# A recurrence whose background products are taken apart into fp32r pieces and laid out anew over the steps

## The chip, the cores and the metric

The kernel runs on one core of a Trainium2 chip. The metric is the device time of one execution in microseconds, the median of several runs. A core has a matrix engine (TensorE, PE; its weight loads are listed as PEld), a vector engine (VectorE, DVE), an activation engine (ScalarE, ACT), a general engine (GpSimd, POOL) and SyncE (SP), which issues transfers. The engines run side by side and wait for each other through semaphores.

## What is computed

A decoder layer with three parts, each on a layer-normalised input and added back. The change lies in the second:

```python
x = x + attn(layernorm(x), ...)                       # 16 sequences x 256 positions x 256 features
x = x + xattn(layernorm(x), ctx, ctx, Wi, bi, Wg, bg, A, Bm, Wo, bo, decay)
x = x + ffn(layernorm(x), ...)                        # shared experts, and 8 routed experts, top 2

def step(carry, xs):                                  # xattn: a scan over 256 positions
    r, state = carry
    qt, kt, vt = xs
    r = decay * r + kt * vt
    inp = (qt * r) @ Wi.T + bi
    gate = sigmoid(inp @ Wg.T + bg)
    blended = gate * state + (1.0 - gate) * inp
    state = tanh(blended @ A.T + inp @ Bm.T)
    return (r, state), state @ Wo.T + bo
```

Only `state` has to go from position to position: `inp`, `gate` and the part of the sum that doesn't hold the state can be had for many positions at once.

## The kernel before

The kernel has three stages, one after the other: attention, the recurrence, and the experts. The change touches `recurrence` alone. It works on slices of 16 positions (T=16) x 16 sequences = 256 columns (W); there are 16 slices (NS). A **turn** n runs the 16 **steps** t=0 to 15 of slice n, and between them, as **background pieces**, work for other slices. Turns -3, -2 and -1 are the **front**: they have no steps and only prepare; turns 16 and 17 finish. The middle turns run in a hardware loop, two per pass.

A step t is a loop over three engines. DVE multiplies gate and state into `blend_hi` (fp16) and `blend_lo` (the remainder; L876, L877, L879). PE multiplies with the parts of `A`: twelve 128x16 products of `blend_hi` and four of `blend_lo` (L1058), onto the sum in `acc`. ACT takes the tanh (L967) and gives the next state, which DVE needs.

Each engine runs its instructions in the order of the code, so a piece that stands behind a step's products on PE must have been issued before the next step's products can be. For slice n+2 these pieces are the input product `ret` x `wi_t` (L1013, four float32 products behind t=4 to 7), ACT's input pass that adds the bias (`inp`, L950, behind t=8), the gate product `inp` x `wg_t` (L1022, four behind t=10 to 13), and ACT's gate tanh (`th`, L959, behind t=14). For slice n+1 they are the sums that don't hold the state, `inp` x `bm_up` and `rest` x `a_half` (L1004, four each). For slice n-1 they are the output product with `wxo_t` (L991, with a bias product, L993) and the transposes of the normalised result (L1040); for slice n-2 the router's scores (L1048, 8 columns); for slice n+3 the transposes of the normalised input (L1031). All products with 256 columns here have float32 operands, but for the bias.

Where each piece stands is written out by hand. For the sums it is this line, step to pieces (0 to 3 with `bm_up`, 4 to 7 with `a_half`):

```python
sums_in = {0: (0,), 2: (1,), 7: (2,), 8: (3,), 9: (4,), 11: (5,), 14: (6,), 15: (7,)}
```

Of the kernel before, what the change touches and what calls it, by code (L numbers as in the profile page):

```python
# [688 lines left out]
def recurrence(nc, sb_, sem_, bank, resid, sums_all, tok3, logits, x2, mhalf, w, cols, ws_parts, ident, ones3, bias_parts):  # L689
# [5 lines left out]
    with ctx:  # L695
# [11 lines left out]
        inp = [sb(f"inp{q}", [P, KB, W]) for q in range(2)]  # L707
        gate = [sb(f"gate{q}", [P, KB, T, B]) for q in range(2)]
        state = [sb(f"state{q}", [P, KB, T, B]) for q in range(2)]
        hbg = sb("hbg", [P, KB])  # L710
        a_half = sb("a_half", [P, KB, E])
# [10 lines left out]
        loaded, cast, rested = sem("span_loaded"), sem("a_cast"), sem("a_rested")  # L722
        stats1, aggr1, ve1_ready, rstd1_ready = sem("in_stats"), sem("in_aggr"), sem("in_ve"), sem("in_rstd")
        xq_ready, xqt_done, ret_ready, inp_done, inp_ready = sem("xq_ready"), sem("xqt_done"), sem("ret_ready"), sem("inp_done"), sem("inp_ready")
        z_done, th_ready, gate_ready, rest_ready, summed = sem("z_done"), sem("th_ready"), sem("gate_ready"), sem("rest_ready"), sem("acc_summed")
# [3 lines left out]
        ws_hi, ws_lo, zeroed, halved = sem("ws_hi_ready"), sem("ws_lo_ready"), sem("state_zeroed"), sem("bias_halved")  # L729
# [36 lines left out]
        with nc.Block() as block:  # L766
# [19 lines left out]
            def _(pool):  # L786
                nc.gpsimd.memset(state[1][:, :, T - 1, :], 0.0).then_inc(zeroed, 1)
                pool.wait_ge(cast, 2)
                nc.gpsimd.tensor_tensor(a_rest[0][:, :, :], a_up[:, :, :], a_part[0][:, :, :], ALU.subtract).then_inc(rested, 1)

                def turn(n, q):
# [13 lines left out]
                    if isinstance(n, int) and n == -LEAD:  # L805
                        pool.wait_ge(cast, 5)
                        nc.gpsimd.tensor_tensor(a_rest[1][:, :, :], a_rest[0][:, :, :], a_part[1][:, :, :], ALU.subtract).then_inc(rested, 1)
# [3 lines left out]
            def _(dve):  # L811
                def rest_part(i, q, h):
                    dve.wait_ge(th_ready, i * 2 + (h + 1))
                    if not isinstance(i, int) or i > 1:
                        dve.wait_ge(summed, i - 1)
                    nc.vector.scalar_tensor_tensor(rest[q][:, h, :], th[:, h, :], -1.0, inp[q][:, h, :], ALU.add, ALU.mult).then_inc(rest_ready, 1)
# [64 lines left out]
                nc.vector.tensor_scalar(hbg[:, :], cols["bg"][:, :], 0.5, None, ALU.mult).then_inc(halved, 1)  # L881
# [35 lines left out]
            def _(act):  # L917
# [4 lines left out]
                nc.scalar.activation(bm_up[:, :, :], w["bm_t"][:, :, :], ACT.Copy, scale=A_UP * UP).then_inc(cast, 1)  # L922
                for i in range(2):
                    act.wait_ge(rested, i + 1)
                    nc.scalar.activation(a_part[i + 1][:, :, :], a_rest[i][:, :, :], ACT.Copy).then_inc(cast, 1)
                act.wait_ge(halved, 1)
                act.wait_ge(zeroed, 1)
                act.sem_inc(tanh_done, 1)

                def turned(i):  # L930
                    act.wait_ge(xft_done, i + 1)
# [12 lines left out]
                def inputs(i, q):  # L944
                    act.wait_ge(inp_done, i + 1)
                    if not isinstance(i, int) or i > 1:
                        act.wait_ge(summed, i - 1)
                    act.sem_inc(waited_act, 1)
                    for n in range(KB):
                        nc.scalar.activation(inp[q][:, n, :], in_i[:, n * W:(n + 1) * W], ACT.Identity, bias=cols["bi"][:, n:n + 1]).then_inc(inp_ready, 1)  # L950

# [9 lines left out]
                def turn(n, q):  # L961
                    for t in range(T):
# [14 lines left out]
                        if t == 8 and here(n + 2):  # L977
                            inputs(n + 2, q)
# [5 lines left out]
            def _(pe):  # L984
# [12 lines left out]
                def sum_up(i, q, piece):  # L997
                    n, k = piece // 2 % 2, piece % 2
                    if piece == 0:
                        pe.wait_ge(inp_ready, i * 2 + 2)  # L1000
                    if piece == 4:
# [3 lines left out]
                    if piece == 7:  # L1005
                        last.then_inc(summed, 1)

                def input_sums(i, n, k):
                    if n == 0 and k == 0:
                        pe.wait_ge(ret_ready, i * 2 + 2)  # L1010
                        if later(i):
                            pe.wait_ge(inp_ready, i * 2)
                    last = nc.tensor.matmul(in_i[:, n * W:(n + 1) * W], w["wi_t"][:, k, n * P:(n + 1) * P], ret[:, k, :], start=(k == 0), stop=(k == KB - 1))  # L1013
# [3 lines left out]
                def gate_sums(i, q, n, k):  # L1017
                    if n == 0 and k == 0:
                        pe.wait_ge(inp_ready, i * 2 + 2)
                        if later(i):  # L1020
                            pe.wait_ge(th_ready, i * 2)
                    last = nc.tensor.matmul(in_z[:, n * W:(n + 1) * W], w["wg_t"][:, k, n * P:(n + 1) * P], inp[q][:, k, :], start=(k == 0), stop=(k == KB - 1))  # L1022
                    if n == KB - 1 and k == KB - 1:
# [10 lines left out]
                def turn_out(i):  # L1034
                    pe.wait_ge(xf_ready, i * 2 + 2)
                    if later(i):
                        pe.wait_ge(xt_ready, i * 2)
                    for k in range(KB):
                        for s in range(SB):
                            last = nc.tensor.transpose(out_t[:, k * W + s * P:k * W + (s + 1) * P], xf[:, s, k * P:(k + 1) * P], ident[:, :])  # L1040
# [26 lines left out]
                sums_in = {0: (0,), 2: (1,), 7: (2,), 8: (3,), 9: (4,), 11: (5,), 14: (6,), 15: (7,)}  # L1067

                def turn(n, q):
                    if isinstance(n, int) and n == -1:  # L1070
                        pe.wait_ge(cast, 6)
# [691 lines left out]
```

## Time and profile before

| what | value |
|---|---|
| median of three runs | 1006.42 us (1004.58 to 1006.85) |
| the profiled execution, and its span | 1008.93 us, 1007.1 us |
| the recurrence's 256 steps, first to last tanh | 291.2 to 598.5 us |
| PE busy, DVE busy | 895.4 us (89%), 648.3 us (64%) |
| ACT busy, POOL busy | 389.5 us (39%), 336.4 us (33%) |

Times in the profile count from the span's start. A busy PE is not PE at its peak: its products are pipelined, and their ends are modelled. A float32 product of 256 columns shows as two records, so a row with x2 is one such product; an fp32r product shows as one.

### The profile page before, as it was taken

To read this page: it belongs to the slowest core of one execution; us is meant where nothing else is said; L and a number is where in the kernel's file an instruction comes from. 1 tells how busy PE (TensorE), PEld (TensorE's weight loads), DVE (VectorE), ACT (ScalarE), POOL (GpSimd) and SP (SyncE) were. 2 spreads that over 40 slices of the span, in tenths; PEclk is the share of its full clock that TensorE was granted. 3 is DMA by queue.
4 is the path that set the end of the run, shared out by engine and by line. 5 is a ranking of instruction groups with operands and counts; after the bars stand their busy time and mean duration, and the time that the engine had idled before them with its cause. 6 is when DMAs were issued, how large, how long until landed. Compare 5 with 4: busy or idle time off the path is not lost. (4 is left out here: it accounts for less than half of the span.)

```text
span 1007.1 us, 24792 instructions
## 1 busy us (share of the span) xinstructions
PE 895.4 (89%) x8969; PEld 780.6 (78%) x8969; DVE 648.3 (64%) x1920; ACT 389.5 (39%) x925; POOL 336.4 (33%) x401
## 2 busy tenths in 40 slices
PE   1759999999999999999999971799799999997796
PEld 1647777777777887888888761699799999996796
DVE  5537878887646677777776647566546656663495
ACT  1434666666222333333333220233244555553131
POOL 4113443344401001001001002677526666664310
PEclk8888999999989999999999865799989999998799
DMA  5299910000110100100100002222244444431673
GB/s 154 84 291 424 386 42 21 21 21 11 63 33 2 44 23 24 42 21 21 35 18 13 18 17 82 84 108 108 77 116 129 137 131 136 136 96 47 223 221 57
DMA packets 80909, 93.62 MB, mean 93 GB/s; under 512 B 19382, under 2 KB 72909, under 8 KB 79566
## 3 DMA queue, kind: packets, MB, share of 16 engines
q1 hardware_dynamic: 71012, 66.52, 21.7%
q0 software_dynamic: 9216, 25.71, 7.1%
q10 hardware_dynamic: 618, 0.54, 0.3%
q8 instruction: 40, 0.66, 0.3%
q14 instruction: 23, 0.19, 0.1%
HBM read 43.32 MB, written 47.32 MB: 90 GB/s over the span
## 5 line engine op out<-in xcount | busy, mean ns | idle before, releaser
L1058 PEld LDWEIGHTS bank<-blend_hi,a_part 128*128 128x128 f16 x3072 | 106.8, 97 | 57.2 <-DVE blend_hi L876 46.8
L967 ACT ACTIVATE state<-bank 128x32 f32<-128x32 f32 x256 | 50.5, 197 | 209.4 <-PE bank L1058 206.4
L1058 PE MATMUL bank<-blend_hi,a_part 128*128 128x16 f16 x3072 | 116.7, 170 | 8.5 <-DVE blend_hi L876 8.5
L1509 POOL DMA_INDIRECT expert_out<-tok,slot_beside x80 | 82.8, 1035 | 78.9 <-ACT tok L1607 59.7
L876 DVE TENSOR_TENSOR blend_hi<-gate,state 128x32 f16<-128x32 f32 x256 | 49.2, 192 | 87.0 <-ACT state L967 86.6
L796 POOL TENSOR_SCALAR ve_in<-mv_in 128x2 f32<-128x2 f32 x16 | 3.5, 217 | 233.4 <-DVE mv_in L835 233.4
L1363 POOL DMA_INDIRECT dispatched<-tok,slot_rank x64 | 64.5, 1007 | 29.1 <-issue 29.1
L1058 PE MATMUL bank<-blend_lo,a_part 128*128 128x16 f16 x1024 | 64.2, 171 | 0.0
L879 DVE TENSOR_TENSOR blend_lo<-blend,blend_hi 128x32 f16<-128x32 f32 x256 | 49.1, 192 | 8.9
L607 PE MATMUL bank<-fwd,xn 128*128 128x256 f32 x128 | 34.0, 413 | 22.4 <-DVE xn L460 22.4
L342 POOL TENSOR_TENSOR ctx_sq<-tok 128x512 f32 (+1 forms) x16 | 16.6, 1039 | 105.3 <-DVE sums_all L531 78.9
L1653 DVE TENSOR_TENSOR shared_hid_lo<-tok,shared_hid_hi 128x512 fp32r<-128x512 f32 x40 | 31.3, 783 | 27.9 <-ACT shared_hid_hi L1624 27.9
L1144 PE MATMUL bank<-shared_x_hi,ws_gate_t_hi 128*128 128x256 f32 x128 | 27.7, 300 | 24.2 <-PEq L1478 12.7
L1649 DVE SCALAR_TENSOR_TENSOR tok<-tok,bank 128x512 f32<-128x512 f32 x40 | 27.5, 687 | 33.5 <-ACT tok L1620 33.5
L1624 ACT ACTIVATE shared_hid_hi<-tok 128x512 fp32r<-128x512 f32 x40 | 25.3, 632 | 59.0 <-DVE tok L1651 59.0
L877 DVE TENSOR_TENSOR blend<-gate,state 128x32 f32<-128x32 f32 x256 | 47.2, 184 | 0.0
L607 PEld LDWEIGHTS bank<-fwd,xn 128*128 128x128 f32 x128 | 25.2, 208 | 27.8 <-DVE xn L460 13.5
L991 PE MATMUL bank<-wxo_t,state 128*128 128x256 f32 x128 | 45.3, 440 | 0.0
L1179 ACT ACTIVATE shared_h<-bank 128x512 f32<-128x512 f32 x32 | 18.9, 590 | 67.9 <-PE bank L1144 67.1
L1185 ACT ACTIVATE shared_hid_hi<-shared_h 128x512 fp32r<-128x512 f32 x32 | 20.2, 632 | 62.6 <-DVE shared_h L1193 62.6
L1013 PE MATMUL bank<-ret,wi_t 128*128 128x256 f32 x128 | 43.5, 430 | 0.8 <-DVE ret L822 0.8
L1004 PE MATMUL bank<-rest,a_half 128*128 128x256 f32 x128 | 44.0, 427 | 0.0
(272 smaller groups left out, 2787.6 us busy)
## 6 DMA issues: line engine op xcount, KB each, us to landing
dispatched<-zeros SPq DMA_DIRECT2D x10, 1088.0 KB, 17.0
tok<-dispatched SPq DMA_DIRECT2D x40, 256.0 KB
expert_out<-zeros SPq DMA_DIRECT2D x8, 1024.0 KB, 10.5
tok<-expert_out POOLq DMA_DIRECT2D x16, 512.0 KB, 8.4
resid<-in_x SPq DMA_DIRECT2D x16, 256.0 KB, 2.7
tok<-in_ctx_t SPq DMA_DIRECT2D x2, 2048.0 KB, 11.6
x_after_attention<-resid SPq DMA_DIRECT2D x16, 256.0 KB, 2.1
resid<-x_after_attention SPq DMA_DIRECT2D x16, 256.0 KB, 2.7
```

The costliest lines, as they stand in the source:

```text
L607: last = nc.tensor.matmul(bank[0][:, m * S:(m + 1) * S], xn[:, k, m * P:(m + 1) * P], fwd[:, k, :], start=(k == 0), stop=(k == SB - 1))
L876: nc.vector.tensor_tensor(blend_hi[:, :, :], gate[q][:, :, t, :], before, ALU.mult).then_inc(hi_ready, 1)
L877: nc.vector.tensor_tensor(blend[:, :, :], gate[q][:, :, t, :], before, ALU.mult).then_inc(blended, 1)
L879: nc.vector.tensor_tensor(blend_lo[:, :, :], blend[:, :, :], blend_hi[:, :, :], ALU.subtract).then_inc(lo_ready, 1)
L967: nc.scalar.activation(state[q][:, :, t, :], acc[q][:, :, t, :], ACT.Tanh, scale=1.0 / (A_UP * UP)).then_inc(tanh_done, 1)
L991: nc.tensor.matmul(out, state[q][:, k, s * (T // SB):(s + 1) * (T // SB), :], w["wxo_t"][:, k, :], start=(k == 0), stop=False)
L1004: last = nc.tensor.matmul(acc[q][:, n].rearrange("p t b -> p (t b)"), lhs[:, k, n * P:(n + 1) * P], rhs[:, k, :], start=(piece == 0), stop ...
L1013: last = nc.tensor.matmul(in_i[:, n * W:(n + 1) * W], w["wi_t"][:, k, n * P:(n + 1) * P], ret[:, k, :], start=(k == 0), stop=(k == KB - 1))
L1058: last = nc.tensor.matmul(acc[q][:, m, t, :], a_part[i][:, k, m * P:(m + 1) * P], operand[:, k, :], start=False, stop=False, skip_group_ch ...
L1363: nc.gpsimd.indirect_dma_start(out=dispatched, out_offset=bass.IndirectOffsetOnAxis(slot[k][:, n:n + 1], 0), in_=rows_all[:, n, :], in_off ...
L1509: nc.gpsimd.indirect_dma_start(out=expert_out, out_offset=bass.IndirectOffsetOnAxis(beside[:, j, k, 1:2].bitcast(U32), 0), in_=yo[j % ECH] ...
L1653: nc.vector.tensor_tensor(flat(hid_lo[q][:, :, :]), tile, flat(hid_hi[q][:, :, :]), ALU.subtract).then_inc(hid_lo_ready, 1)
```

## The change

The two kinds of float32 products that read `inp` are computed as three fp32r products each: both operands are split into a high and a low part, and high x high, low x high and high x low are summed. The weights are split once, in the front, on ACT and GpSimd (`wg_hi`, `wg_lo`, `bm_hi`, `bm_lo`). The input is split in each turn: ACT writes the high part `inp_hi` behind t=8 and the full `inp`, which DVE still reads, behind t=9. PE then adds `inp_hi` times the negative identity (`minus_ident`) to the sum in PSUM (`take_high`), and ACT reads what is left as the low part, one half behind t=10 and one behind t=11 (`inputs_low`). The gate product has twelve fp32r pieces behind t=10, 11 and 12, four each; the sum with `bm` has twelve in `inputs_in`; `a_half`, `wi_t` and `wxo_t` stay float32 products. Scores move from t=3 to 6 to t=4 to 7, and the transposes of the result are cut in two halves, behind t=14 and t=15. The attention stage and the experts are untouched.

```diff
-                    lhs, rhs = (bm_up, inp[q]) if piece < 4 else (a_half, rest[q])
-                    last = nc.tensor.matmul(acc[q][:, n].rearrange("p t b -> p (t b)"), lhs[:, k, n * P:(n + 1) * P], rhs[:, k, :], start=(piece == 0), stop=False, skip_group_check=True)
...
+                def sum_inputs(i, q, c):
+                    if c == 0:
+                        pe.wait_ge(inp_lo_ready, i * 2 + 2)
+                    n, k, part = c // 6, c // 3 % 2, c % 3
+                    lhs, rhs = ((bm_hi, inp_hi[q]), (bm_lo, inp_hi[q]), (bm_hi, inp_lo[q]))[part]
...
+                def take_high(i, q, n):
+                    if n == 0:
+                        pe.wait_ge(inp_ready, i * 4 + 4)
+                    nc.tensor.matmul(in_i[:, n * W:(n + 1) * W], minus[:, :], inp_hi[q][:, n, :], start=False, stop=True, skip_group_check=True).then_inc(inp_taken, 1)
...
+                    products = [(lhs, inp_hi[q], n, k) for n in range(KB) for lhs in (wg_hi, wg_lo) for k in range(KB)]
+                    products += [(wg_hi, inp_lo[q], n, k) for n in range(KB) for k in range(KB)]
+                    for c in range(third * 4, third * 4 + 4):
+                        lhs, rhs, n, k = products[c]
+                        if c == 8:
+                            pe.wait_ge(inp_lo_ready, i * 2 + 2)
...
+                def inputs_low(i, q, n):
+                    act.wait_ge(inp_taken, i * 2 + 2)
+                    nc.scalar.activation(inp_lo[q][:, n, :], in_i[:, n * W:(n + 1) * W], ACT.Identity, bias=cols["bi"][:, n:n + 1]).then_inc(inp_lo_ready, 1)
...
                         if t == 8 and here(n + 2):
-                            inputs(n + 2, q)
+                            inputs_high(n + 2, q)
+                        if t == 9 and here(n + 2):
+                            inputs(q)
+                        if t in (10, 11) and here(n + 2):
+                            inputs_low(n + 2, q, t - 10)
...
-                sums_in = {0: (0,), 2: (1,), 7: (2,), 8: (3,), 9: (4,), 11: (5,), 14: (6,), 15: (7,)}
+                inputs_in = {0: (0,), 2: (1,), 8: (2, 3), 9: (4, 5), 11: (6, 7), 12: (8, 9), 14: (10, 11)}
+                rest_in = {8: 0, 9: 1, 13: 2, 15: 3}
```

The first place is TensorE's queue in a full turn of the loop, steps t=10 to t=12. The rows of one step are its twelve `blend_hi` and four `blend_lo` products (first column: the code line), and behind them its background pieces. Of before, from the piece behind t=10 to the piece behind t=12:

```order
L1022 MATMUL bank<-inp,wg_t 128x256
L1058 MATMUL bank<-blend_hi,a_part 128x16 x12
L1058 MATMUL bank<-blend_lo,a_part 128x16 x4
L1022 MATMUL bank<-inp,wg_t 128x256
L1004 MATMUL bank<-rest,a_half 128x256
L1058 MATMUL bank<-blend_hi,a_part 128x16 x12
L1058 MATMUL bank<-blend_lo,a_part 128x16 x4
L1022 MATMUL bank<-inp,wg_t 128x256
L1058 MATMUL bank<-blend_hi,a_part 128x16 x12
L1058 MATMUL bank<-blend_lo,a_part 128x16 x4
L1022 MATMUL bank<-inp,wg_t 128x256
```

Of the changed kernel, from the pieces behind t=10 to those behind t=12:

```order
L1059 MATMUL bank<-inp_hi,wg_hi 128x256 x2
L1059 MATMUL bank<-inp_hi,wg_lo 128x256 x2
L1044 MATMUL bank<-inp_hi,minus_ident 128x256 x2
L1094 MATMUL bank<-blend_hi,a_part 128x16 x12
L1094 MATMUL bank<-blend_lo,a_part 128x16 x4
L1059 MATMUL bank<-inp_hi,wg_hi 128x256 x2
L1059 MATMUL bank<-inp_hi,wg_lo 128x256 x2
L1024 MATMUL bank<-inp_hi,bm_hi 128x256
L1024 MATMUL bank<-inp_hi,bm_lo 128x256
L1094 MATMUL bank<-blend_hi,a_part 128x16 x12
L1094 MATMUL bank<-blend_lo,a_part 128x16 x4
L1059 MATMUL bank<-inp_lo,wg_hi 128x256 x4
```

One or two float32 products behind a step have become six fp32r products, and the two with `minus_ident` stand behind t=10.

The second place is the same queue at the start of a turn, t=0 to t=2. Of before:

```order
L991 MATMUL bank<-wxo_t,state 128x256
L1004 MATMUL bank<-inp,bm_up 128x256
L1058 MATMUL bank<-blend_hi,a_part 128x16 x12
L1058 MATMUL bank<-blend_lo,a_part 128x16 x4
L991 MATMUL bank<-wxo_t,state 128x256
L993 MATMUL bank<-bias_parts,ones 128x256
L1058 MATMUL bank<-blend_hi,a_part 128x16 x12
```

Of the changed kernel:

```order
L1013 MATMUL bank<-wxo_t,state 128x256
L1024 MATMUL bank<-inp_hi,bm_hi 128x256
L1094 MATMUL bank<-blend_hi,a_part 128x16 x12
L1094 MATMUL bank<-blend_lo,a_part 128x16 x4
L1013 MATMUL bank<-wxo_t,state 128x256
L1015 MATMUL bank<-bias_parts,ones 128x256
L1094 MATMUL bank<-blend_hi,a_part 128x16 x12
```

The `bm_up` products behind t=0 and t=2 have become one fp32r product each.

The third place is ScalarE's queue in a full turn from t=8 on (rows of registers and semaphores stand there too). Of the changed kernel:

```order
L960 ACTIVATE inp_hi<-bank,col_bi 128x256 x2
L984 REGISTER_ALU
L985 ACTIVATE state<-bank 128x2x16
L964 ACTIVATE inp<-bank,col_bi 128x256 x2
L984 REGISTER_ALU
L985 ACTIVATE state<-bank 128x2x16
L967 ISA
L968 ACTIVATE inp_lo<-bank,col_bi 128x256
L984 REGISTER_ALU
L985 ACTIVATE state<-bank 128x2x16
L968 ACTIVATE inp_lo<-bank,col_bi 128x256
L984 REGISTER_ALU
```

Of before, the tanh of t=8 and what follows it:

```order
L967 ACTIVATE state<-bank 128x2x16
L950 ACTIVATE inp<-bank,col_bi 128x256 x2
L967 ACTIVATE state<-bank 128x2x16
L967 ACTIVATE state<-bank 128x2x16
```

Two passes behind one tanh have become six behind four tanhs; the `ISA` row ahead of the first low pass belongs to its wait for the products with `minus_ident`.

## Rows read from the trace of the kernel before

**Rows 1.** The page: the span.
```profile
span 1007.1 us, 24792 instructions
```

**Rows 2.** Waits in 291.2 to 598.5 us: who waited for whom, us, times, longest.
```profile
ACT state L967 <- PE bank L1058: 206.4, 228, 2.2
```

**Rows 3.** Timeline of all engines, 399.3 to 401.9: start, us covered, engine, instruction.
```profile
399.76 0.68 PE L1022 MATMUL bank<-inp,wg_t 128*128 128x256 f32 x2
399.94 0.20 ACT L967 ACTIVATE state<-bank 128x32 f32<-128x32 f32 x1 [0.90 <-PE bank L1058]
...
400.42 0.46 PE L1058 MATMUL bank<-blend_hi,a_part 128*128 128x16 f16 x12
...
400.86 0.68 PE L1022 MATMUL bank<-inp,wg_t 128*128 128x256 f32 x2
401.05 0.20 ACT L967 ACTIVATE state<-bank 128x32 f32<-128x32 f32 x1 [0.91 <-PE bank L1058]
...
401.38 0.59 PE L1004 MATMUL bank<-rest,a_half 128*128 128x256 f32 x2
...
401.81 0.25 PE L1058 MATMUL bank<-blend_hi,a_part 128*128 128x16 f16 x4
```

**Rows 4.** Timeline of ScalarE, 387.8 to 408: first tanh of turns 5 and 6.
```profile
387.98 0.20 ACT L967 ACTIVATE state<-bank 128x32 f32<-128x32 f32 x1 [1.16 <-PE bank L1058]
...
407.13 0.20 ACT L967 ACTIVATE state<-bank 128x32 f32<-128x32 f32 x1 [1.16 <-PE bank L1058]
```

**Rows 5.** Timeline of TensorE, 391.6 to 404.1: pieces and small products of steps.
```profile
391.60 0.68 PE L991 MATMUL bank<-wxo_t,state 128*128 128x256 f32 x2
392.12 0.27 PE L993 MATMUL bank<-bias_parts,ones 128*128 128x256 bf16 x1
392.23 0.29 PE L1048 MATMUL bank<-gate_t,xt 128*128 128x8 f32 x2
392.37 0.45 PE L1058 MATMUL bank<-blend_hi,a_part 128*128 128x16 f16 x12
...
392.77 0.37 PE L1048 MATMUL bank<-gate_t,xt 128*128 128x8 f32 x2
393.00 0.68 PE L1013 MATMUL bank<-ret,wi_t 128*128 128x256 f32 x2
...
403.83 0.38 PE L1031 MATMUL bank<-ident,xq 128*128 128x128 f32 x2
404.05 0.45 PE L1058 MATMUL bank<-blend_hi,a_part 128*128 128x16 f16 x12
```

**Rows 6.** Timeline of TensorE, 714.8 to 715.3: fp32r products of the shared experts.
```profile
714.83 0.40 PE L1144 MATMUL bank<-shared_x_lo,ws_gate_t_hi 128*128 128x256 f32 x2
715.07 0.40 PE L1144 MATMUL bank<-shared_x_hi,ws_gate_t_lo 128*128 128x256 f32 x2
```

**Rows 7.** Groups by line and shape, 291.2 to 598.5: busy us, mean ns of one, idle before.
```profile
L950 ACT ACTIVATE inp<-bank,col_bi 128x256 f32<-128x256 f32 x28 | 11.7, 470 | 0.0
```

**Rows 8.** Timeline of all engines, 278 to 282: slice 0 in the front.
```profile
278.91 0.84 ACT L950 ACTIVATE inp<-bank,col_bi 128x256 f32<-128x256 f32 x2 [3.53 <-PE bank L1013]
...
279.80 1.99 PE L1022 MATMUL bank<-inp,wg_t 128*128 128x256 f32 x8 [0.15 <-ACT inp L950]
...
281.92 0.84 ACT L959 ACTIVATE th<-bank,hbg 128x256 f32<-128x256 f32 x2 [2.17 <-PE bank L1022]
```

**Rows 9.** Busy time of each engine in three stretches, granted clock, DMA.
```profile
293.00:296.00 3.00, 2.48 (x52) 1.75 (x48) 2.24 (x12) 1.11 (x4) 0.00 (x0) 1.00 0.00 0
297.00:303.00 6.00, 6.00 (x63) 4.21 (x63) 2.14 (x14) 1.35 (x5) 0.00 (x0) 0.50 0.01 3
392.00:395.00 3.00, 3.00 (x59) 2.57 (x58) 2.39 (x12) 0.90 (x3) 0.00 (x0) 1.00 0.02 5
```

**Rows 10.** Timeline of TensorE, 570.4 to 572: small products of two steps.
```profile
570.47 0.51 PE L1058 MATMUL bank<-blend_hi,a_part 128*128 128x16 f16 x12
...
571.94 0.51 PE L1058 MATMUL bank<-blend_hi,a_part 128*128 128x16 f16 x12
```

More of the change, by code:

```diff
@@ L707, in recurrence @@
         inp = [sb(f"inp{q}", [P, KB, W]) for q in range(2)]
+        inp_hi, inp_lo = ([sb(f"inp{part}{q}", [P, KB, W], F32R) for q in range(2)] for part in ("_hi", "_lo"))
+        wg_hi, wg_lo, bm_hi, bm_lo = (sb(name, [P, KB, E], F32R) for name in ("wg_hi", "wg_lo", "bm_hi", "bm_lo"))
         gate = [sb(f"gate{q}", [P, KB, T, B]) for q in range(2)]
@@ L710, in recurrence @@
         hbg = sb("hbg", [P, KB])
+        minus = sb("minus_ident", [P, P], F32R)
         a_half = sb("a_half", [P, KB, E])
@@ L922, in _ @@
                 nc.scalar.activation(bm_up[:, :, :], w["bm_t"][:, :, :], ACT.Copy, scale=A_UP * UP).then_inc(cast, 1)
+                nc.scalar.activation(wg_hi[:, :, :], w["wg_t"][:, :, :], ACT.Copy).then_inc(cast, 1)
+                nc.scalar.activation(minus[:, :], ident[:, :], ACT.Copy, scale=-1.0).then_inc(cast, 1)
+                act.wait_ge(cast, 4)
+                nc.scalar.activation(bm_hi[:, :, :], bm_up[:, :, :], ACT.Copy).then_inc(cast, 1)
                 for i in range(2):
-                    act.wait_ge(rested, i + 1)
+                    act.wait_ge(lows, (1, 4)[i])
                     nc.scalar.activation(a_part[i + 1][:, :, :], a_rest[i][:, :, :], ACT.Copy).then_inc(cast, 1)
-                act.wait_ge(halved, 1)
-                act.wait_ge(zeroed, 1)
+                act.wait_ge(prepared, 2)
                 act.sem_inc(tanh_done, 1)
                 def turned(i):
-                    act.wait_ge(xft_done, i + 1)
+                    act.wait_ge(xft_done, i * 2 + 2)
                     if later(i):
@@ L1032, in turn_in, with turn_out @@
                     last.then_inc(xqt_done, 1)
-                def turn_out(i):
-                    pe.wait_ge(xf_ready, i * 2 + 2)
-                    if later(i):
+                def turn_out(i, s):
+                    pe.wait_ge(xf_ready, i * 2 + (s + 1))
+                    if later(i) and s == 0:
                         pe.wait_ge(xt_ready, i * 2)
                     for k in range(KB):
-                        for s in range(SB):
-                            last = nc.tensor.transpose(out_t[:, k * W + s * P:k * W + (s + 1) * P], xf[:, s, k * P:(k + 1) * P], ident[:, :])
+                        last = nc.tensor.transpose(out_t[:, k * W + s * P:k * W + (s + 1) * P], xf[:, s, k * P:(k + 1) * P], ident[:, :])
                     last.then_inc(xft_done, 1)
@@ L1078, in turn @@
                             project(n - 1, 1 - q, t // 2, t % 2)
-                        if 3 <= t < 7 and here(n - 2):
-                            score(n - 2, (t - 3) // 2, (t - 3) % 2)
+                        if 4 <= t < 8 and here(n - 2):
+                            score(n - 2, (t - 4) // 2, t % 2)
                         if 4 <= t < 8 and here(n + 2):
                             input_sums(n + 2, (t - 4) // 2, t % 2)
-                        if 10 <= t < 14 and here(n + 2):
-                            gate_sums(n + 2, q, (t - 10) // 2, t % 2)
+                        if 10 <= t < 13 and here(n + 2):
+                            gate_sums(n + 2, q, t - 10)
+                        if t == 10 and here(n + 2):
+                            for half in range(KB):
+                                take_high(n + 2, q, half)
                         if here(n + 1):
-                            for piece in sums_in.get(t, ()):
-                                sum_up(n + 1, 1 - q, piece)
+                            for c in inputs_in.get(t, ()):
+                                sum_inputs(n + 1, 1 - q, c)
+                            if t in rest_in:
+                                sum_rest(n + 1, 1 - q, rest_in[t])
                         if t in (13, 14) and here(n + 3):
                             turn_in(n + 3, t - 13)
-                        if t == 15 and here(n - 1):
-                            turn_out(n - 1)
+                        if t in (14, 15) and here(n - 1):
+                            turn_out(n - 1, t - 14)
                 program(turn, pe)
```

59 lines of the change are left out of this document (33 added, 26 removed).

## The prediction

> **What bounds the kernel now.** I began with the page and its span of 1007.1 us [rows 1]. The change touches only the recurrence, 256 steps from 291.2 us to 598.5 us, so the waits of that stretch came next: ScalarE's (ACT's) state tanh waits for the step products of TensorE (PE), 206.4 us in 228 waits [rows 2]. Then I read single steps in the timelines.
>
> A step is a loop through three engines. PE issues twelve products of `blend_hi` and four of `blend_lo`, ACT takes the tanh, VectorE (DVE) makes the next `blend_hi`. With one float32 background product on PE the tanhs start at 399.94 and 401.05 and the products at 400.42 [rows 3]: tanh to next products 0.48 us, products to tanh 0.63, together 1.10 to 1.11. That is the floor, 1.10. PE has issued the sixteen small products 0.44 us after their start (400.42 to 400.86) and is then free for background pieces; when these outlast the loop, the next step comes late.
>
> What pieces cost there: the first float32 product of a step takes 0.52 us until the next starts (400.86 to 401.38), the second 0.43 (401.38 to 401.81) [rows 3]. A step whose small products were never waited for takes 0.40 (392.37 to 392.77) [rows 5]. So a step that PE bounds lasts 0.40 + 0.09 + its pieces, with 0.43 for a float32 product, 0.11 for a bias product (392.12 to 392.23), 0.14 for a score behind others and 0.23 for one that comes first (392.77 to 393.00), 0.11 for a 128-column transpose (two in 403.83 to 404.05) [rows 5]. Up to 0.61 us of pieces is free.
>
> This rule rebuilds a turn of 16 steps. Two float32 products (t=0, 2, 7, 11) or one and four transposes (t=15): 5 x 1.35 = 6.75. One product (t=1, 8, 9, 10, 12; the bias of t=1 fits): 5 x 1.10 = 5.50. t=3, product, bias, score: 0.49+0.43+0.11+0.14 = 1.17. t=4 to 6, score and input product, and t=13, 14, product and two transposes: 1.14 to 1.15, 5.70 in all. Sum 19.12; turn 5 took 407.13 - 387.98 = 19.15 [rows 4]. So about 1.5 us of each turn lies above sixteen floors (17.6), and it lies where pieces pile up.
>
> **The change part by part.** (a) Eight float32 products of a turn (four with `bm_up`, four with `wg_t`) become 24 fp32r ones, and two with `minus_ident` are added. Before, the recurrence has no fp32r product; the nearest rows are those of the shared experts, where pairs of 128x256 ones start at 714.83 and 715.07 [rows 6]: 0.12 us each. Bounds for one here: 0.107, its 256 columns at 2.4 GHz (the bias row, also 256 columns in one pass, took 0.11), and 0.20, half of the 0.40 that a pair's two overlapping records cover, if nothing of loading and draining overlaps in a short group. I take 0.12, because the groups here are two to six long and fed from the same kind of tiles, and 0.09 once per step for the first piece, as for float32.
>
> The Trainium skill's page "TensorE: Matmul & The Clock Gate", section "Back-to-back issue gap", puts the isolated gap at N/2.4 + 2.5 ns, which is an estimate of 109 ns for 256 columns. By that the sum would gain another 3.4 us (24 pieces on the path, 26 less those at t=0 and 2, x 0.011 x 13 turns); the row with 0.12 decides.
>
> (b) The pieces are laid out anew. By step:
> t=0 and 2: product plus one fp32r, 0.55, under 0.61: 1.10. t=1: as before, 1.10. t=3: the score has left, 0.54: 1.10. Together 4.40.
> t=4 to 7: score and input product each: 4 x 1.14 = 4.56.
> t=8, 9: two fp32r and one `a_half` product: 0.49+0.24+0.43 = 1.16, twice 2.32.
> t=10, 11, 12: six fp32r each: 0.49+0.72 = 1.21, together 3.63 (before 1.10, 1.35, 1.10).
> t=13: `a_half` and two transposes, 1.14. t=14: two fp32r and four transposes, 0.49+0.24+0.43 = 1.16. t=15: `a_half` and two transposes, 1.14.
> Sum 18.35 against 19.12 by the same rule: 0.77 us less a turn. Thirteen turns (1 to 13) have the full pattern or nearly: **-10.0 us**.
>
> (c) Where ACT made one pair of input passes behind t=8, it now makes a pair behind t=8, a pair behind t=9, and one pass behind each of t=10 and t=11. One pass takes 0.47 us and a pair covers 0.84 [rows 7, 8], which fits beside a 0.20 us tanh in 1.10. The pass behind t=10 is the delicate one: it waits for the products with `minus_ident`, and behind it on ACT waits the tanh of step 11, and for that DVE and all of step 12. Counted from the start of step 10's products, PE ends issuing at 1.21; the last result lands 0.16 later (the 0.40 of a pair less its 0.24 [rows 6]), ACT needs 0.13 to start (281.92 behind PE's end at 279.80 + 1.99 [rows 8]), and the pass takes 0.47, to 1.97, of which the next instruction overlaps 0.10 (a pair of 0.47 covers 0.84). That leaves ACT free at 1.87; step 11's products start at 1.21 and their tanh is due at 1.21+0.63 = 1.84. It comes 0.03 late, at most 0.1 if the landing takes longer, and PE's own pieces behind step 11 outlast the loop by 0.11, which hides it. I cost it at nothing; uncovered it would be 0.1 x 13 = 1.3 us. GpSimd's two extra subtractions and ACT's three extra casts run under the front's first normalisation; uncovered they would cost some 2 us once.
>
> (d) The front (three turns before the first step) has no steps to hide behind. From ACT's input pass to its gate tanh took 281.92 - 278.91 = 3.01 us [rows 8]. Now: high pass 0.84, the full pass 0.84, two products with `minus_ident` 0.24 and 0.29 until ACT starts, low pass 0.84, four fp32r 0.48 and again 0.29, and 0.09 start-up: 3.9. Twice on the path (slices 0 and 1) that is 1.8; for slice 1 other products stood between the old ones anyway, worth 0.3, and PE then has two fp32r more queued ahead of step 0, 0.24: **+1.7 us**, bounds +0.5 (all of it beside other work) and +3.
>
> (e) Turns 0, 14 and the tail run partly at half clock: the granted clock was 0.50 from 297 to 303 [rows 9], and around 571 us one float32 product fills a step to 571.94 - 570.47 = 1.47 [rows 10]. Turn 0 loses piled products at t=7 but gets three full ones in its slow part: 0. Turn 14 saves 0.6 at t=0 to 3 and gives back 0.2. Behind the last step two transposes fewer are queued: 0.2. Together **-0.6**.
>
> Sum: -10.0 + 1.7 - 0.6 = **-8.9 us**. The profiled execution took 1008.93 us (span 1007.1), 2.5 above the median of 1006.42; against its own time that makes 1000.0, against the median 997.5. I predict 997.5.
>
> **The rivals.** *Clock falls in the turn (slower).* A turn would get less streaming where transposes replace products: t=13 to 15 hold two float32 products, two fp32r and eight transposes. Before, the clock stood at 1.00 from 392 to 395, where every step had one product; it was 0.50 from 297 on, after 293 to 296, where PE had only two such products in three steps [rows 9]. The new stretch lies between these if transposes do nothing for the clock, and well above if they do. The Trainium skill, same page "TensorE: Matmul & The Clock Gate", section "Part 4: PE-mode transpose", says that a transpose doesn't count as busy for the clock the way a product does. By that rule it is close; if that section's rule doesn't bear on these transposes, the case is gone. Price by rows: a fall lasted at least 6 us, in which a step with one float32 product takes 1.47 for 1.14 [rows 9, 10]; five such steps are 1.7 us, with fp32r steps at half clock some 2.5. Each turn of thirteen: +22 to +32, so 1020 to 1030. It decides from four or five falls on (8.9 / 2). Chance 0.10.
>
> *Short fp32r groups do not chain.* At 0.20 each instead of 0.12, the 24 pieces on the path add 1.9 us a turn, +25: about 1022. The break-even is 0.15. The rows of the shared experts speak against it. Chance 0.04.
>
> *The gain is eaten.* Pieces at 0.14, the ACT pass 0.1 late and a front of +3 us leave 10.0 - 6.2 - 1.3 - 3.0 + 0.6, within 2 us of before: 1004.4 to 1008.4. Chance 0.08.
>
> *More is hidden than I count.* With 0.107 for fp32r, t=8 to 12 and 14 shrink by 24 x 0.013 = 0.31, x 13 = 4.1, and with a front of +0.5 another 1.2: 992.2. If fp32r has no start-up either, all six reach the floor: 3 x 0.06 + 3 x 0.11 = 0.51, x 13 = 6.6, and 1.2: 989.7. These ends share the forecast's mechanism.
>
> **How the numbers follow.** Forecast with its bounds 0.78, clock 0.10, no chaining 0.04, eaten 0.08. A measurement tells about 0.2% here, 2 us. Faster by more 0.78, within 0.08, slower 0.14. The range runs from 991, between the two cases with more hidden, to 1004.5, where the eaten case begins.
>
> **What would show it.** Right: starts of the tanhs 1.10 apart at t=0 to 3, 1.14 at 4 to 7, 1.16 at 8, 9 and 14, 1.21 at 10 to 12; a turn near 18.35; first step near 292.3; fp32r products 0.12 apart; granted clock 1.00 through turns 1 to 13. Wrong: clock rows of 0.50 inside these turns; tanh of step 11 waiting behind the low pass; a first step after 294; t=10 to 12 above 1.3.

## The result and the profile after

The changed kernel takes 998.79 us (median, 998.64 to 999.22), the kernel before 1006.21 us beside it. The ratio is 0.9929, with a 95% interval of 0.9912 to 0.9947: 7.4 us or 0.7% faster. The forecast was 997.5, range 991 to 1004.5. The profiled execution took 998.64 us.

The page of the changed kernel, its span [rows 1]:

```profile
span 996.8 us, 25199 instructions
```

The waits of its recurrence: ScalarE's tanh waits for the step products 167.1 us in all, where it was 206.4 [rows 2].

```profile
ACT state L985 <- PE bank L1094: 167.1, 219, 1.8
```

Where the two profiled executions differ, by the starts of tanhs and of the stage's first ScalarE pass (`a_up`):

| part | before, us | after, us | difference | forecast |
|---|---|---|---|---|
| attention stage, untouched | 268.34 | 266.32 | -2.02 | 0 |
| front, `a_up` to the first tanh | 22.91 | 25.47 | +2.56 | +1.7 |
| turn 0 | 20.33 | 18.97 | -1.36 | 0 |
| turns 1 to 13 | 248.75 | 240.13 | -8.62 | -10.0 |
| turns 14 and 15 | 38.15 | 37.87 | -0.28 | -0.4 |
| last tanh to the end | 408.64 | 408.04 | -0.60 | -0.2 |
| span | 1007.1 | 996.8 | -10.3 | -8.9 |

The profiled execution of before took 2.7 us more than its median (1008.93 against 1006.21), that of after its median, so 10.3 between the traces and 7.4 between the medians are no contradiction. In the front and in turns 1 to 13 the change accounts for +2.56 - 8.62 = -6.1. The first line is not its doing, as that stage has the same code. There the granted clock differed. Busy time by stretch follows, with the granted clock in the last column but two; first before, then after:

```profile
78.00:81.00 3.00, 3.00 (x12) 2.72 (x11) 1.92 (x5) 1.93 (x3) 1.04 (x1) 0.50 1.00 424
```

```profile
78.00:81.00 3.00, 3.00 (x15) 2.35 (x16) 1.96 (x6) 2.58 (x6) 1.09 (x3) 1.00 1.00 421
297.00:299.00 2.00, 2.00 (x36) 1.59 (x35) 0.49 (x3) 0.20 (x1) 0.00 (x0) 0.50 0.03 8
300.00:551.00 251.00, 250.95 (x4396) 218.62 (x4392) 181.54 (x899) 107.03 (x369) 24.58 (x52) 1.00 0.08 25
```

In the same code the clock was still at 0.50 in 78 to 81 us before and at 1.00 after. The third line lies in turn 0: half clock as in [rows 9], but over by 300 us instead of 303. The last one says that the clock stood at 1.00 through turns 1 to 13.

A turn in the middle, ScalarE's timeline, turn 5, to set beside [rows 4] (start, us covered):

```profile
384.45 0.20 ACT L985 ACTIVATE state<-bank 128x32 f32<-128x32 f32 x1 [0.94 <-PE bank L1094]
385.56 0.20 ACT L985 ACTIVATE state<-bank 128x32 f32<-128x32 f32 x1 [0.91 <-PE bank L1094]
...
393.44 0.20 ACT L985 ACTIVATE state<-bank 128x32 f32<-128x32 f32 x1 [0.94 <-PE bank L1094]
...
394.60 0.20 ACT L985 ACTIVATE state<-bank 128x32 f32<-128x32 f32 x1
...
395.75 0.20 ACT L985 ACTIVATE state<-bank 128x32 f32<-128x32 f32 x1 [0.22 <-PE bank L1094]
396.65 0.47 ACT L968 ACTIVATE inp_lo<-bank,col_bi 128x256 fp32r<-128x256 f32 x1 [0.70 <-PE bank L1044]
397.05 0.20 ACT L985 ACTIVATE state<-bank 128x32 f32<-128x32 f32 x1
...
398.26 0.20 ACT L985 ACTIVATE state<-bank 128x32 f32<-128x32 f32 x1 [0.65 <-PE bank L1094]
399.47 0.20 ACT L985 ACTIVATE state<-bank 128x32 f32<-128x32 f32 x1 [1.02 <-PE bank L1094]
...
402.91 0.20 ACT L985 ACTIVATE state<-bank 128x32 f32<-128x32 f32 x1 [0.94 <-PE bank L1094]
```

The turn takes 402.91 - 384.45 = 18.46 us. The step t=0 takes 385.56 - 384.45 = 1.11, t=8 1.16, t=9 1.15, t=10 1.30, t=11 and 12 1.21 each. The low pass at 396.65 ends in time: the tanh of step 11 starts at 397.05, 0.60 behind its products. These products, on TensorE:

```profile
393.26 0.36 PE L1024 MATMUL bank<-inp_lo,bm_hi 128*128 128x256 f32 x1
393.46 0.28 PE L1024 MATMUL bank<-inp_hi,bm_hi 128*128 128x256 f32 x1
...
395.16 0.45 PE L1094 MATMUL bank<-blend_hi,a_part 128*128 128x16 f16 x12
395.47 0.24 PE L1094 MATMUL bank<-blend_lo,a_part 128*128 128x16 f16 x4
395.66 0.48 PE L1059 MATMUL bank<-inp_hi,wg_hi 128*128 128x256 f32 x2
...
396.21 0.39 PE L1044 MATMUL bank<-inp_hi,minus_ident 128*128 128x256 f32 x2
396.45 0.46 PE L1094 MATMUL bank<-blend_hi,a_part 128*128 128x16 f16 x12
396.77 0.24 PE L1094 MATMUL bank<-blend_lo,a_part 128*128 128x16 f16 x4
396.87 0.48 PE L1059 MATMUL bank<-inp_hi,wg_hi 128*128 128x256 f32 x2
...
397.42 0.28 PE L1024 MATMUL bank<-inp_hi,bm_hi 128*128 128x256 f32 x1
397.54 0.28 PE L1024 MATMUL bank<-inp_hi,bm_lo 128*128 128x256 f32 x1
397.66 0.46 PE L1094 MATMUL bank<-blend_hi,a_part 128*128 128x16 f16 x12
```

Read as [rows 3, 5]: a pair of fp32r products takes 0.24 (396.21 to 396.45), a single one 0.12 (397.42, 397.54, 397.66), the first of a step 0.08 more (393.26 to 393.46). Step 11 lasts 397.66 - 396.45 = 1.21. Step 10 lasts 396.45 - 395.16 = 1.29, not 1.21: its first gate product starts 0.19 behind the last group of small products (395.47 to 395.66), in step 11 0.10 (396.77 to 396.87). Turn 5 is one of those that run in the hardware loop, turns 4 to 11. In turn 3, which is written out ahead of the loop, the same place in step 10 takes 0.10 (358.56 to 358.66):

```profile
358.56 0.25 PE L1094 MATMUL bank<-blend_lo,a_part 128*128 128x16 f16 x4
358.66 0.48 PE L1059 MATMUL bank<-inp_hi,wg_hi 128*128 128x256 f32 x2
```

### The profile page after: what moved, and what is told of

Same layout as the page of the kernel before. It is cut to its first block and busy times, and to the rows that moved or that the text cites. A ratio compares the mean times of both kernels' runs of the same rounds, so it can differ in the third digit from the quotient of the medians.

```text
span 996.8 us, 25199 instructions
## 1 busy us (share of the span) xinstructions
PE 885.8 (89%) x9114; PEld 788.6 (79%) x9129; DVE 650.2 (65%) x1920; ACT 415.1 (42%) x992; POOL 338.4 (34%) x403
## 5 line engine op out<-in xcount | busy, mean ns | idle before, releaser
L1094 PEld LDWEIGHTS bank<-blend_hi,a_part 128*128 128x128 f16 x3072 | 103.4, 97 | 43.0 <-DVE blend_hi L883 34.2
L985 ACT ACTIVATE state<-bank 128x32 f32<-128x32 f32 x256 | 50.8, 198 | 169.4 <-PE bank L1094 167.1
L607 PEld LDWEIGHTS bank<-fwd,xn 128*128 128x128 f32 x128 | 25.2, 208 | 26.5 <-DVE xn L460 12.0
L1227 ACT ACTIVATE shared_hid_hi<-shared_h 128x512 fp32r<-128x512 f32 x32 | 20.3, 633 | 62.1 <-DVE shared_h L1235 62.1
L1094 PEld LDWEIGHTS bank<-blend_lo,a_part 128*128 128x128 f16 x1024 | 43.7, 97 | 0.0
```

The lines of the kernel that those rows point to most:

```text
L607: last = nc.tensor.matmul(bank[0][:, m * S:(m + 1) * S], xn[:, k, m * P:(m + 1) * P], fwd[:, k, :], start=(k == 0), stop=(k == SB - 1))
L985: nc.scalar.activation(state[q][:, :, t, :], acc[q][:, :, t, :], ACT.Tanh, scale=1.0 / (A_UP * UP)).then_inc(tanh_done, 1)
L1094: last = nc.tensor.matmul(acc[q][:, m, t, :], a_part[i][:, k, m * P:(m + 1) * P], operand[:, k, :], start=False, stop=False, skip_group_ch ...
```

## The experiments

Each starts from the changed kernel unless it says otherwise. "Turns" is the time of turns 1 to 13 in its trace, between tanh starts; this leaves out the front and the parts at half clock. A single step, as t=7, is given by its median over these turns unless the text says mean.

**Old places.** The fp32r products where the float32 ones stood, and the scores and transposes back at their places of before as well (not all lines of the edit are shown):

```diff
-                    for c in range(third * 4, third * 4 + 4):
+                    for c in range(part * 3, part * 3 + 3):
...
-                inputs_in = {0: (0,), 2: (1,), 8: (2, 3), 9: (4, 5), 11: (6, 7), 12: (8, 9), 14: (10, 11)}
-                rest_in = {8: 0, 9: 1, 13: 2, 15: 3}
+                inputs_in = {0: (0, 1, 2), 2: (3, 4, 5), 7: (6, 7, 8), 8: (9, 10, 11)}
+                rest_in = {9: 0, 11: 1, 14: 2, 15: 3}
...
```

> The fp32r products of the change at the places of the old ones: three behind each of t=10 to 13 for the gate, three behind each of t=0, 2, 7, 8 for the sum, scores behind t=3 to 6, all four transposes behind t=15. Theory (a step lasts 0.49 us plus its pieces, at least 1.10; 0.12 us an fp32r product): t=0, 2, 7, 11 take 1.28, t=3 1.17, t=4 to 6 and 14 1.14, t=15 1.35, the others 1.10, a turn 18.8; over thirteen turns about half of the gain of the change is lost, total near 1003 us. Rival (only the cheaper product matters, its place doesn't): 999 us, as the change. Rival (only the places matter): 1006 us, as before.

1004.19 us, ratio 0.9974 (0.9964 to 0.9985). Turns 245.83, 18.91 each where 18.8 was expected; t=0, 2, 7 1.29, t=11 1.27, t=15 1.36. Most of the 0.1 missed stands at t=10, 1.18 for 1.10. So cheaper products alone give 2.9 us of the 8.6, and both rivals fall.

**Places only.** The kernel before, with scores and transposes moved as in the change:

```diff
-                        if 3 <= t < 7 and here(n - 2):
-                            score(n - 2, (t - 3) // 2, (t - 3) % 2)
+                        if 4 <= t < 8 and here(n - 2):
+                            score(n - 2, (t - 4) // 2, t % 2)
...
-                        if t == 15 and here(n - 1):
-                            turn_out(n - 1)
+                        if t in (14, 15) and here(n - 1):
+                            turn_out(n - 1, t - 14)
```

> The kernel before, float32 products kept, with only the two moves of the change that need no fp32r: scores behind t=4 to 7 instead of t=3 to 6, and the transposes of the result two behind t=14 and two behind t=15. Theory by the same rule: t=3 falls from 1.17 to 1.10, t=7 rises from 1.35 to 1.58, t=14 rises from 1.14 to 1.35, t=15 falls from 1.35 to 1.14; 0.16 us more a turn, total near 1008 us. Rival (these moves are what gains): near 1003 us.

1007.61 us, ratio 1.0016 (1.0002 to 1.0030). Turns 251.59, 0.22 more a turn where 0.16 was expected; t=3 1.10, t=7 1.57, t=14 1.36, t=15 1.14 as the rule has it. The rest is at t=0, 1.38 in the mean instead of 1.33, and at t=4, 1.17 in the mean instead of 1.14. Both losses stand in the hardware loop alone: t=4 takes 1.24 to 1.25 in turns 4, 6, 8 and 10 and 1.14 to 1.15 in the others from turn 2 on, here and in the changed kernel. With the scores at their old places (the kernel before, and **Old places**) it takes 1.14 in all of these turns. So that loss belongs to the moved scores, not to fp32r. The moves alone cost 2.8 us and fp32r at the old places gave 2.9; only fp32r with all pieces laid out anew gave 8.6.

**More pieces.** Two more fp32r products behind each of t=10 to 12:

```diff
+                    for _ in range(2):
+                        nc.tensor.matmul(out_l[:, W:2 * W], wg_hi[:, 0, 0:P], inp_hi[q][:, 0, :], start=True, stop=True, skip_group_check=True)
```

> The changed kernel with two more fp32r products behind each of t=10, 11 and 12 (their result is not used). Theory: these steps are bound by TensorE's queue, so each costs its 0.12 us in full: 0.72 us a turn, 14 turns, plus some 0.3 in the front: near 1009 us. Rival (the steps are held by ScalarE's extra passes or by the loop, and the pieces lie beside it): within 2 us of 999.

1010.36 us, ratio 1.0045 (1.0029 to 1.0062). Turns 249.28, 9.15 more, or 0.70 a turn for six products: 0.117 each. TensorE's timeline at t=10, with the added pair at 400.93:

```profile
399.93 0.45 PE L1096 MATMUL bank<-blend_hi,a_part 128*128 128x16 f16 x12
...
400.93 0.40 PE L1063 MATMUL bank<-inp_hi,wg_hi 128*128 128x256 f32 x2
401.17 0.40 PE L1044 MATMUL bank<-inp_hi,minus_ident 128*128 128x256 f32 x2
401.41 0.46 PE L1096 MATMUL bank<-blend_hi,a_part 128*128 128x16 f16 x12
```

The added pair takes 0.24 (400.93 to 401.17) and the step 401.41 - 399.93 = 1.48. So these steps are bound by TensorE, and the price of 0.12 holds.

**No transposes in the loop.** The transposes of input and result are left out in turns 4 to 11, so part of the result is missing:

```diff
+                    if not isinstance(i, int):
+                        pe.sem_inc(xqt_done, 1)
+                        return
```

(and the same in `turn_out`, with `xft_done`).

> The changed kernel without TensorE's transposes of input and result in the eight turns of the hardware loop, so part of the result is left out; the products stay. It asks whether transposes held the clock behind t=13 to 15, where then only one float32 product, two fp32r, and one float32 product are left. If they did not matter: granted clock 1.00 through the loop, t=13 to 15 at 1.10, 998 us. If they did: stretches of 0.50 in the loop's turns, each with 1.7 to 2.5 us of delay, 1002 to 1018 us.

999.71 us, ratio 0.9932 (0.9910 to 0.9954). The stretch of turns 1 to 13 in the view by stretches:

```profile
313.50:552.50 239.00, 237.39 (x4137) 200.48 (x4135) 175.50 (x866) 101.72 (x350) 23.59 (x50) 1.00 0.09 27
```

The clock stayed at 1.00. Turns 239.42, 0.7 less than with transposes; t=13 and 14 go to 1.10. So transposes did not hold the clock, and the rival of a falling clock had no footing here. That the whole is not faster than 998.79 lies outside these turns, in code that is the same. In this execution the first tanh comes 27.1 us behind `a_up`, 1.6 more than in the changed kernel, after a spell of half clock in the front (granted clock 0.50 from 284 to 287 us); turn 0 took 1.1 us more, and the part behind the last tanh 1.6.

**Low part on GpSimd**, without the two products with `minus_ident` and ScalarE's two low passes:

```diff
+                        for k in range(KB):
+                            nc.gpsimd.tensor_tensor(inp_lo[q][:, k, :], inp[q][:, k, :], inp_hi[q][:, k, :], ALU.subtract).then_inc(inp_lo_ready, 1)
```

> The changed kernel with the low part of the input made on GpSimd (full minus high, two passes of 128x256) instead of by TensorE's two products with minus_ident and ScalarE's two passes. Theory: t=10 has four fp32r pieces instead of six and falls from 1.25 to 1.10, 0.15 us a turn, and the front loses one hop through TensorE: near 996.5 us. Rival (GpSimd's passes come too late for the gate products behind t=12, or slow VectorE's step operations beside them): 999 us or more, with VectorE's operations longer than 0.19 us or TensorE idle ahead of the low gate products.

1007.92 us, ratio 1.0024 (1.0010 to 1.0038). My theory missed, the rival it was set against holds. Turns 248.89, and t=10 takes 1.82 (median) instead of falling to 1.10. All engines at that place:

```profile
398.49 1.42 POOL L807 TENSOR_TENSOR inp_lo<-inp,inp_hi 128x256 fp32r<-128x256 f32 x2
...
398.77 0.51 DVE L888 TENSOR_TENSOR blend_hi<-gate,state 128x32 f16<-128x32 f32 x1 [0.42 <-ACT state L986]
399.19 0.76 DVE L889 TENSOR_TENSOR blend<-gate,state 128x32 f32<-128x32 f32 x1
...
399.33 0.46 PE L1088 MATMUL bank<-blend_hi,a_part 128*128 128x16 f16 x12 [0.22 <-DVE blend_hi L888]
...
399.99 0.19 DVE L891 TENSOR_TENSOR blend_lo<-blend,blend_hi 128x32 f16<-128x32 f32 x1
...
400.53 0.20 ACT L986 ACTIVATE state<-bank 128x32 f32<-128x32 f32 x1 [1.80 <-PE bank L1088]
```

GpSimd's two passes run from 398.49 to 399.91. `blend_hi`, 0.19 us elsewhere, starts at 398.77 and takes 0.51, to 399.28, about the end of the first pass (half of 1.42: 399.20); `blend` starts at 399.19 and takes 0.76, to 399.95, the end of the second. Then `blend_lo`, the step's last products and the tanh follow, each late; this step took 2.00. In the turns that took 1.82, `blend` came through between the two passes in 0.18 and `blend_lo` was stretched instead, to 0.60. The Trainium skill's page "SBUF — State Buffer", section "SBUF: two separate sides", says that VectorE and GpSimd share a pair of SBUF ports, which a VectorE operation with two SBUF inputs and a GpSimd operation that reads SBUF hold in turn for a whole instruction. By that rule, this trace agrees: VectorE's ends fall on GpSimd's.

**The same with one operand**, to see whether GpSimd's second input matters. The low part is not computed; the pass writes the full input times a constant:

```diff
-                            nc.gpsimd.tensor_tensor(inp_lo[q][:, k, :], inp[q][:, k, :], inp_hi[q][:, k, :], ALU.subtract).then_inc(inp_lo_ready, 1)
+                            nc.gpsimd.tensor_scalar(inp_lo[q][:, k, :], inp[q][:, k, :], 0.0001, None, ALU.mult).then_inc(inp_lo_ready, 1)
```

> The kernel with the low part on GpSimd, but its passes read one tensor (the full input times a constant) instead of two, so the low part is not computed and the output is another. It asks what stretched VectorE's two products behind t=10 from 0.19 to 0.51 and 0.76 us. If GpSimd's second operand did it: VectorE's operations 0.19 us there, t=10 near 1.10, some 997 us. If any GpSimd pass that reads a large tensor does it beside a VectorE operation with two inputs: they stay stretched, t=10 above 1.5, 1003 us or more.

1000.46 us, ratio 0.9932 (0.9912 to 0.9952). Turns 239.39, t=10 1.18 (median). The whole is above the 997 expected because the front took 28.3 us here, with the granted clock at 0.50 from 283.5 to 290.4. GpSimd, then VectorE:

```profile
400.10 1.88 POOL L807 TENSOR_SCALAR inp_lo<-inp 128x256 fp32r<-128x256 f32 x2
```

```profile
400.26 0.28 DVE L888 TENSOR_TENSOR blend_hi<-gate,state 128x32 f16<-128x32 f32 x1 [0.42 <-ACT state L986]
400.47 0.18 DVE L889 TENSOR_TENSOR blend<-gate,state 128x32 f32<-128x32 f32 x1
```

Inside GpSimd's 1.88 us VectorE's two-input operations took 0.28 and 0.18. So my second branch fell and the first holds nearly: this GpSimd pass does not block them to its end, the one with two tensor operands does. What is left is a short hold at its start: `blend_hi` took 0.26 to 0.28 in the eight turns where it started 0.16 to 0.18 behind the pass, and 0.19 where it started 0.26 or more behind it. The operation changed along with the number of its operands (a multiplication for a subtraction); which of the two matters is not told apart. Here the rule of the Trainium skill, as stated for any GpSimd operation that reads SBUF, says more than the measurement, and the measurement decides. GpSimd's own passes are slower in this form, 0.94 us here for 0.71.

**Score last:**

```diff
-                        if 4 <= t < 8 and here(n - 2):
-                            score(n - 2, (t - 4) // 2, t % 2)
                         if 4 <= t < 8 and here(n + 2):
                             input_sums(n + 2, (t - 4) // 2, t % 2)
+                        if 4 <= t < 8 and here(n - 2):
+                            score(n - 2, (t - 4) // 2, t % 2)
```

> The changed kernel with the score behind the input product instead of ahead of it, behind t=4 to 7. Theory: a score costs 0.23 us where it comes first (its two weight loads stand open) and 0.14 behind another product, so these steps fall from 1.14 to the floor of 1.10, 0.17 us a turn in twelve turns: near 996.8 us. Rival (the score costs the same anywhere): 998.8 us.

995.20 us, ratio 0.9900 (0.9877 to 0.9923). Turns 237.95, 2.2 less than the change, as expected. TensorE:

```profile
389.69 0.68 PE L1037 MATMUL bank<-ret,wi_t 128*128 128x256 f32 x2
390.20 0.28 PE L1084 MATMUL bank<-gate_t,xt 128*128 128x8 f32 x2
390.35 0.46 PE L1094 MATMUL bank<-blend_hi,a_part 128*128 128x16 f16 x12
...
391.45 0.46 PE L1094 MATMUL bank<-blend_hi,a_part 128*128 128x16 f16 x12
```

Behind the input product a score takes 0.14 to 0.15 (390.20 to 390.35), where ahead of it it took 0.23 [rows 5]. The step is 1.10, the floor.

**Score last, GpSimd's low part and the sum spread:**

```diff
+                inputs_in = {0: (0,), 1: (1,), 2: (2,), 3: (3,), 8: (4, 5), 9: (6, 7), 10: (8,), 11: (9,), 12: (10,), 14: (11,)}
```

> Both of the other two edits, low part on GpSimd and score last, and the sum's pieces spread further: one behind each of t=0 to 3, two behind t=8 and 9, one behind t=10, 11, 12 and 14. Theory: t=1 and 3 1.15, t=8 and 9 1.16, t=13 and 15 1.14, all others at the floor of 1.10; a turn 17.9 instead of 18.47, near 991.5 us. Rival (what is saved on TensorE comes back as a later chain, from VectorE or GpSimd): 995 us or more.

1002.16 us, ratio 0.9974 (0.9958 to 0.9990). Turns 244.27; by the medians every step is within 0.02 of the forecast (t=1, 3 1.16, t=11, 12 and 14 1.10) but t=10, 1.83. One collision cost more than all the spreading gave.

**Score last and the sum spread**, the low part left as in the change:

```diff
+                inputs_in = {0: (0,), 1: (1,), 2: (2,), 3: (3,), 8: (4, 5), 9: (6, 7), 11: (8,), 12: (9,), 14: (10, 11)}
```

> The changed kernel with the score behind the input product, and with one fp32r piece of the sum moved from behind each of t=11 and t=12 to behind t=1 and t=3; low part as in the change. Theory (0.49 us plus pieces, 0.12 a piece): t=11 and 12 fall from 1.21 to 1.10, t=1 and 3 rise from 1.10 to 1.16, 0.11 us less a turn than with the score last alone, near 993.7 us. Rival (TensorE's pieces sum to the same, so the place of two of them gives nothing): 995.2 us.

992.83 us, ratio 0.9864 (0.9844 to 0.9883). Turns 236.42, 1.5 less than with the score last alone (1.4 expected); t=11 and 12 1.10, t=1 and 3 1.16. By its ratio this is the best kernel of the study, together with the next one.

**Order in the front**, on top of the last:

```diff
                         pool.wait_ge(cast, 7)
+                        pool.wait_ge(xq_ready, 2)
```

> The kernel with the score last and the sum's pieces spread, in which GpSimd waits for VectorE's first normalisation to be ready before it makes the low parts of the weights. Theory: in the front of the change, GpSimd's two new subtractions run beside VectorE's two normalising passes (2.62 us together for some 0.74 alone) and hold them up, and everything in the front follows from these; with the wait the two passes take 0.74 us and the first step comes 1.9 us sooner after the stage's start (23.4 us instead of 25.3), near 991 us. Rival (the front's length is set by the passes and products behind the normalisation, or the low parts are then late for the gate products): 25 us from the stage's start to the first tanh, 992.8 us or more.

993.15 us, ratio 0.9864 (0.9837 to 0.9891): no measurable difference to the last. That GpSimd stretches the passes is shown; what this costs the front is not as I thought. VectorE's two normalising passes of slice 0 and what GpSimd did beside them, first in the kernel before, then in the changed one, then here:

```profile
273.56 1.16 POOL L807 TENSOR_TENSOR a_rest<-a_rest,a_part 128x512 f32<-128x512 f32 x1
273.63 1.56 DVE L841 TENSOR_SCALAR xq<-resid,mv_in,rstd_in 128x256 f32<-128x256 f32 x2 [1.24 <-POOL rstd_in L798]
```

```profile
271.56 1.27 POOL L811 TENSOR_TENSOR wg_lo<-wg_t,wg_hi 128x512 fp32r<-128x512 f32 x1
271.63 2.62 DVE L848 TENSOR_SCALAR xq<-resid,mv_in,rstd_in 128x256 f32<-128x256 f32 x2 [1.24 <-POOL rstd_in L802]
...
272.79 1.31 POOL L812 TENSOR_TENSOR bm_lo<-bm_up,bm_hi 128x512 fp32r<-128x512 f32 x1
```

```profile
271.23 2.75 PE L1101 MATMUL bank<-wxo_t 128*128 128x256 f32 x12
...
271.84 0.74 DVE L849 TENSOR_SCALAR xq<-resid,mv_in,rstd_in 128x256 f32<-128x256 f32 x2 [1.24 <-POOL rstd_in L802]
...
272.73 1.27 POOL L812 TENSOR_TENSOR wg_lo<-wg_t,wg_hi 128x512 fp32r<-128x512 f32 x1 [0.92 <-DVE xq L849]
...
273.81 0.60 PE L1069 MATMUL bank<-ident,xq 128*128 128x128 f32 x4
...
277.38 0.47 ACT L961 ACTIVATE inp_hi<-bank,col_bi 128x256 fp32r<-128x256 f32 x1 [0.38 <-PE bank L1038]
```

With GpSimd quiet the passes take 0.74 us instead of 1.56 and 2.62. But slice 0's transposes start only at 273.81, because TensorE is until then in the front's warming products, which stand ahead of them in its queue (271.23, 2.75 us). The front went from 25.26 us to 24.51, 0.75 of the 1.9 expected: the next cover, those products, took the rest.

## Why the prediction was right, point by point

**The step rule** (0.49 us plus pieces, floor 1.10) and the fp32r price of 0.12 are shown: by the added pieces (0.117 each), by the old places, and by the steps of the changed kernel, t=1 to 3 1.10, t=5 to 7 1.14, t=8 and 9 1.16, t=11 and 12 1.21, t=14 1.16.

**Turns 1 to 13: -8.62 instead of -10.0.** The term was too large by 0.11 a turn. By the mean of turns 2 to 12: t=4 1.18 for 1.14, t=10 1.24 for 1.21, t=15 1.17 for 1.14, t=0 1.12 for 1.10. That of t=4 is shown to come from the moved scores. That of t=15 is not new, as this step lay above the rule before too (1.37 for 1.35). At t=0, 4 and 10 the extra time stands ahead of the first piece, and only in the hardware loop: in turns 2, 3 and 12 t=10 took 1.21 to 1.22 and t=4 1.14, the rule's values, and in turns 4 to 11 t=10 took 1.25 to 1.30. The same waits stand there in and out of the loop, so the waits as such are not the cause; what in the loop costs the time stays open. Before the change TensorE's gap at t=10 was as short in the loop as outside.

**ScalarE's low pass, costed at nothing:** right. In turn 5 it starts 0.20 behind step 11's products and the tanh is not late, and steps 11 and 12 take the rule's 1.21.

**GpSimd's two subtractions, costed at nothing: this step failed.** They did not stay under the normalisation, they ran beside it and stretched VectorE's passes from 1.56 to 2.62 us. ScalarE's first input pass came 11.40 us behind `a_up` instead of 10.57, 0.83 late. In the last experiment, without that collision, it came 0.73 sooner than with the same places and the collision (10.57, 277.38 - 266.81, against 11.30). That 10.57 is also the time of before is chance: there the passes took 1.56, and here the warming products set it.

**The front: +2.56 instead of +1.7,** inside its bounds. 0.83 is that step. Input pass to gate tanh of slice 0 took 281.65 - 277.72 = 3.93 us, 3.9 forecast; slice 1's part added 0.49, and the products queued ahead of step 0 another 0.33.

**Turn 0, 14 and the tail: -1.4 and -0.9 instead of -0.6 in all,** and -2.0 in the untouched attention stage. In the main these are the clock's: half clock in turn 0 lasted until 303 before and until 300 after. Turn 0 took 18.97 us in the changed kernel and 21.00 in the one with the score last and the sum spread, whose steps are no dearer, but where half clock lasted from 294 to 304; the front took 25.2 to 27.1 with the same code. A part of turn 0 can be the change's, which the prediction put at 0: where half clock lasted 6.8 to 6.9 us in it, turn 0 took 20.3 with the float32 products (the kernel before, **Places only**) and 19.5 to 20.1 with fp32r (**Old places**, **Score last**, **No transposes in the loop**).

**The rivals:** a falling clock did not come, and without the transposes it did not come either; fp32r pieces do chain; ScalarE is not a bound. Of the eaten gain only the front came, and in part, +2.56 for +3. Nor was more hidden than counted: the steps of six pieces took 1.21, start-up included. The number 997.5 came out 1.3 below the measured 998.8, with a front too hopeful by 0.9 and a sum of turns by 1.4. That is 2.3 in all. What made up for the other 1.0 in the medians is not shown, and so far the closeness of the number is luck.

## What to carry to other kernels

When an in-order engine serves a loop with a fixed latency, write down the free time per iteration and the price of each piece at its place (first or behind another), and pack the pieces into it: here moving the scores and two pieces of the sum gave 3.7 us more in turns 1 to 13 (240.13 to 236.42) and 6 us in the medians, without touching the arithmetic. Before putting a two-operand pass on GpSimd, look at which two-input VectorE operations run at that moment; two of 0.7 us beside critical operations made a step 0.6 to 0.7 us longer in each turn. Compare parts between marks in the trace, not whole times, because untouched stages move them: the attention stage alone ended up to 4.8 us apart between traces.

## What the runs showed of the hardware that was not expected

- A GpSimd `tensor_tensor` of 128x256 with both operands in SBUF (0.71 to 0.73 us) holds a two-input VectorE operation until it ends: 0.51 and 0.76 us for operations of 0.19. A GpSimd `tensor_scalar` of the same size does not: 0.28 at its start, 0.18 behind that.
- GpSimd's `tensor_tensor` of 128x512 stretches VectorE passes with one tensor input too: two `tensor_scalar` passes of 128x256 float32, 0.74 us alone, took 1.56 beside one of them and 2.62 beside two. Each pass that was stretched ended 0.14 to 0.15 us behind the end of one of GpSimd's.
- A score product (float32, 8 columns) costs 0.23 us on TensorE as a step's first piece and 0.14 behind a 256-column product.
- The same attention stage ended 2.0 us sooner in the trace of the changed kernel than in that of before, with the clock back at 1.00 in 78 to 81 us in one and still at 0.50 in the other. Over all twelve traces its end lies between 263.5 and 268.3 us.
- A background product ahead of which TensorE waits on semaphores can start later in a hardware loop than outside it: step 10 of the changed kernel took 1.25 to 1.30 us in turns 4 to 11 and 1.21 to 1.22 in turns 2, 3 and 12. The reason is open.
